# Cross-attention and routed-expert kernel: loop over groups unrolled, first group's attention in halves, a new instruction order on each engine

### Which function is being tuned?

```python
def reference(x, ctx, gate_w, w_gate, w_up, w_down, ws_gate, ws_up, ws_down):
    # x (16,128,128) f32, ctx (16,77,128) f32
    h = gelu(einsum('eth,efh->etf', layernorm(x), ctx))          # 77 context rows per batch row
    x = x + einsum('etf,efh->eth', h, ctx)
    t = layernorm(x).reshape(2048, 128)                           # 2048 tokens
    shared = silu(t @ ws_gate) * (t @ ws_up) @ ws_down            # M = 64
    scores = sigmoid(t @ gate_w.T)                                # 16 experts
    topk_w, topk_idx = top_k(scores, 2)
    topk_w = topk_w / (topk_w.sum(-1, keepdims=True) + 1e-20) * 2.5
    route = zeros((2048, 16)).at[arange(2048)[:, None], topk_idx].set(topk_w)
    g = einsum('th,ehm->etm', t, w_gate); u = einsum('th,ehm->etm', t, w_up)
    eo = einsum('etm,emh->eth', silu(g) * u, w_down)              # all 16 experts, dense
    return x + (einsum('te,eth->th', route, eo) + shared).reshape(x.shape)
```

### What was edited?

The loop is gone: every engine's work for all four groups is one written list, and each engine has a new order. Attention of group 0 goes in two halves of two rows each, and each half has PSUM banks of its own from the first transposes to the second layer norm. The layer norm of groups 2 and 3 is applied by ScalarE. The weights' first 256 columns are loaded, cast and subtracted apart from the rest, and ScalarE's casts of weights stand behind the first group's GELU. Gate and up products of the first slots stand ahead of the routing weights of group 0. Ring buffers now have `gated` 6 deep and `act` 4 deep, with waits for their release. The 0/1 spreading matrix is built on the chip by one GpSimd instruction from the identity; it was loaded. The number of dummy matmuls in the prologue goes from 24 to 14. The output transposes of a group use `pY`; they used `pA`.

```diff
+        t0_bank, t_bank = [pG[0], pG[1]], [None, pG[0], pG[1], pG[0]]
+        h0_bank, h_bank = [pU[0], pU[1]], [None, pU[0], pU[1], pU[0]]
+        o0_bank, o_bank = [pR[0], pY], [None, pR[1], pY, pY]
+        n0_bank = [pA, pR[0]]
@@ loads (sync)
-            sp.dma_start(wraw[:, 0], w_gate).then_inc(ld_w[0], 16)
+            sp.dma_start(wraw[:, 0, 0:W0], w_gate[:, 0:W0]).then_inc(ld_w0[0], 16)
+            sp.dma_start(wraw[:, 1, 0:W0], w_up[:, 0:W0]).then_inc(ld_w0[1], 16)
+            sp.dma_start(wraw[:, 0, W0:], w_gate[:, W0:]).then_inc(ld_w[0], 16)
-            sp.dma_start(spread16[:, :, :, :], spread01).then_inc(ld_spread, 16)
@@ gpsimd
-            for g in range(NG): ...   # ln1 scales
-            w_lo(shL[:, :], shraw[:, :], shH[:, :], 1)
-            ln2_scales(0, chain_before, True)
-            w_lo(wL[:, 0], wraw[:, 0], wH[:, 0], 2)
-            w_lo(wL[:, 1], wraw[:, 1], wH[:, 1], 3)
-            ln2_scales(1, chain_before + 1)
+            ln1_scales0(0)
+            ln1_scales0(1)
+            ln1_scales(1)
+            ln1_scales(2, with_bias=True)
+            ln1_scales(3, with_bias=True)
+            ln2_scales0(0)
+            ln2_scales0(1)
+            w_lo(shL[:, :], shraw[:, :], shH[:, :], W_SH)
+            w_lo(wL[:, 0, 0:W0], wraw[:, 0, 0:W0], wH[:, 0, 0:W0], W_G0)
+            w_lo(wL[:, 1, 0:W0], wraw[:, 1, 0:W0], wH[:, 1, 0:W0], W_U0)
+            w_lo(wL[:, 0, W0:], wraw[:, 0, W0:], wH[:, 0, W0:], W_G)
+            w_lo(wL[:, 1, W0:], wraw[:, 1, W0:], wH[:, 1, W0:], W_U)
+            sh_lo(0, wlo_ok, W_U)
+            spread_matrix()
+            w_lo(shdL[:, :], shd[:, :], shdH[:, :], W_SHD)
+            ln2_scales(1)
+            w_lo(wL[:, 2], wraw[:, 2], wH[:, 2], W_D)
+            act_lo(0)
+            x_lo(1)
...
+            def spread_matrix():
+                pool.tensor_tensor(spread[:, :, :, :].rearrange("p s a m -> p (s a) m"),
+                                   identf[:, 0:E].unsqueeze(2).to_broadcast([128, E, M]),
+                                   identf[:, E:2 * E].unsqueeze(2).to_broadcast([128, E, M]),
+                                   ALU.add).then_inc(spread_ok, 1)
@@ scalar
-            evac(0)
-            w_hi(shH[:, :], shraw[:, :], ld_sh)
-            w_hi(wH[:, 0], wraw[:, 0], ld_w[0])
-            gelu(0)
-            evac(1)
...
+            evac0(0)
+            evac0(1)
+            gelu0(0)
+            evac(1)
+            gelu0(1)
+            ln1_apply(2)
+            ln1_apply(3)
+            gelu(1)
+            w_hi(shH[:, :], shraw[:, :], ld_sh)
+            w_hi(wH[:, 0, 0:W0], wraw[:, 0, 0:W0], ld_w0[0])
+            w_hi(wH[:, 1, 0:W0], wraw[:, 1, 0:W0], ld_w0[1])
+            evac(2)
+            x_hi0(0)
+            x_hi0(1)
+            ln2_evac0(0)
+            ln2_evac0(1)
...
@@ vector
+            residual0(0)
+            ln2_stats(0, 2)
+            ln2_aggr(0, 2)
+            residual0(1)
+            ln2_stats(2, 4)
+            ln2_aggr(2, 4)
+            ln2_apply0(0)
+            ln2_apply0(1)
+            x_lo0(0)
+            x_lo0(1)
+            logit_bounds(0)
...
@@ tensor
-            with pe.Fori(0, NG - 1) as g:
-                slots(g, True)
-            slots(NG - 1, False)
+            keep_warm(12)
+            transposes0(0)
+            transposes0(1)
+            attend0(0)
+            transposes1(1)
+            attend0(1)
+            attend_out0(0)
+            attend_out0(1)
+            attend(1)
+            keep_warm(2)
+            transposes1(2)
+            ln2_transposes0(0)
+            ln2_transposes0(1)
+            attend(2)
+            transposes1(3)
+            logits(0)
+            shared(0, pU[1], W_SH)
+            attend_out(1)
+            attend_out(2)
+            gate(0, W_G0, W_G0)
+            gate(1)
+            attend(3)
+            gate(2, W_G, W_G)
+            gate(3)
+            up(0, W_U0, W_U0)
+            up(1)
+            attend_out(3)
+            up(2, W_U, W_U)
+            up(3)
+            gate(4)
+            route_transposes(0)
+            gate(5)
+            up(4)
+            up(5)
+            spread_route(0)
+            spread_route(1)
+            gate(6)
...
+            down(5)
+            route_transposes(1)
+            up(9)
...
```

More of the change, by code:

```diff
@@ L210, in xattn_moe_kernel, with n_ev, cols @@
         st_out = sem("st_out")
[L212 to L222, removed]
+        def n_ev(g, half=1):
+            return half + 1 if g == 0 else g + 2
+        def cols(half):
+            return slice(half * HT, (half + 1) * HT)
+        W_SH, W_G0, W_U0, W_G, W_U, W_SHD, W_D = 1, 2, 3, 4, 5, 6, 7
         block = es.enter_context(nc.Block())
@@ L255, in _ @@
[L255 to L258, removed]
+            sp.dma_start(wraw[:, 2], w_down).then_inc(ld_w[2], 16)
+            store(0, 4, 1)
+            store(4, 8, 2)
+            store(8, 12, 3)
+            store(12, 14, 4)
+            store(14, 16, 5)
             sp.wait_ge(st_out, 16 * (NG + 1))
@@ new lines, in _ @@
+            act_lo(11)
+            act_lo(12)
+            x_lo(2)
+            act_lo(13)
+            act_lo(14)
+            act_lo(15)
+            sh_lo(2, actL_ok, 16)
+            act_lo(16)
+            act_lo(17)
+            act_lo(18)
+            act_lo(19)
+            act_lo(20)
+            x_lo(3)
+            act_lo(21)
+            act_lo(22)
+            act_lo(23)
+            sh_lo(3, actL_ok, 24)
+            act_lo(24)
+            act_lo(25)
+            act_lo(26)
+            act_lo(27)
@@ L479, in _ @@
-            with a.Fori(0, NG - 1) as g:
-                slots(g, True)
-            slots(NG - 1, False)
+            silu(4)
+            silu(5)
+            ln2_apply(1, 0, 4)
+            act_hi(0)
+            silu(6)
+            ln2_evac(1)
+            x_hi(1)
+            act_hi(1)
+            act_hi(2)
+            act_hi(3)
+            logit_silus(1)
+            act_hi(4)
+            silu(7)
+            sh_silu_(1, pU[0])
+            act_hi(5)
+            silu(8)
+            sh_hi(1)
@@ new lines, in _ @@
+            ln2_apply(2, 0, 2)
+            ln2_apply(2, 2, 4)
+            route_evac(1)
+            silu(9)
+            act_hi(6)
+            act_hi(7)
+            silu(10)
+            ln2_evac(2)
+            act_hi(8)
+            silu(11)
+            act_hi(9)
+            y_copy(0)
+            x_hi(2)
+            silu(12)
+            logit_silus(2)
+            act_hi(10)
+            silu(13)
+            act_hi(11)
+            silu(14)
+            act_hi(12)
+            silu(15)
@@ new lines, in _ @@
+            sh_silu_(2, pU[0])
+            silu(16)
+            ln2_apply(3, 0, 2)
+            act_hi(13)
+            route_evac(2)
+            sh_hi(2)
+            silu(17)
+            act_hi(14)
+            ln2_apply(3, 2, 4)
+            act_hi(15)
+            silu(18)
+            ln2_evac(3)
+            act_hi(16)
+            silu(19)
+            y_copy(1)
+            act_hi(17)
+            x_hi(3)
+            silu(20)
+            logit_silus(3)
+            act_hi(18)
+            silu(21)
@@ new lines, in _ @@
+            act_hi(19)
+            silu(22)
+            act_hi(20)
+            silu(23)
+            act_hi(21)
+            sh_silu_(3, pU[0])
+            act_hi(22)
+            silu(24)
+            route_evac(3)
+            act_hi(23)
+            sh_hi(3)
+            silu(25)
+            y_copy(2)
+            silu(26)
+            act_hi(24)
+            silu(27)
+            act_hi(25)
+            silu(28)
+            act_hi(26)
+            silu(29)
+            act_hi(27)
+            silu(30)
@@ L538, in ln2_aggregate, with ln2_stats, ln2_aggr @@
-            def ln2_aggregate():
-                for b in range(GB):
+                v.tensor_tensor(sl, o_bank[g][:, :].rearrange("s (b h) -> s b h", h=H), sl, ALU.add).then_inc(x1_ok, 1)
+            def ln2_stats(b0, b1):
+                v.wait_ge(x1_ok, n_ev(b0 // GB, (b0 % GB) // 2 if b1 - b0 == 2 else 1))
+                for b in range(b0, b1):
+                    last = v.bn_stats(st2[:, b, :], xs[:, b, :])
+                chain(last)
+            def ln2_aggr(b0, b1):
+                for b in range(b0, b1):
@@ new lines, in apply_route, with last_out_add @@
+            def apply_route(n):
+                v.wait_ge(gated_ok, n + 1)
+                v.wait_ge(r_ps, n + 1)
+                if n >= FBUF:
+                    v.wait_ge(actL_ok, n - FBUF + 1)
+                v.tensor_tensor(act[:, n % FBUF], pR[n % 2][:, :], gated[:, n % GBUF], ALU.mult).then_inc(act_ok, 1)
+            def last_out_add(half):
+                g = NG - 1
+                for b in range(2 * half, 2 * half + 2):
+                    v.wait_ge(yt_ps, g + 1 + b)
+                    sl = xs[:, g * GB + b, :]
+                    last = v.tensor_tensor(sl, y_last[b][:, 0:H], sl, ALU.add)
+                last.then_inc(y_ok, 1)
@@ new lines, in _ @@
```

(328 more changed lines are left out.)

828 lines of the change are left out of this document (359 added, 469 removed).

### What does the profiler show before the change?

How to read it: one execution, slowest core, us unless ns; L and a number is a source line. 1 busy time by engine, 2 the same in 40 slices (tenths; PEclk the granted TensorE clock), 3 DMA queues, 4 the chain that set the end, 5 groups by cost and what they waited for, 6 DMA issues and landing times.

```text
span 128.5 us, 1998 instructions
## 1 busy us (share of the span) xinstructions
PE 111.8 (87%) x530; PEld 88.4 (69%) x532; DVE 91.8 (71%) x272; ACT 66.3 (52%) x122; POOL 71.5 (56%) x80
## 2 busy tenths in 40 slices
PE   6763794699979999969999995999999699999991
PEld 2232783697758888657788884878888478888881
DVE  2785279864997699772987898369799854975612
ACT  4022836362569735447775443778554364736310
POOL 5357259380509889428079873524987625474610
PEclk9999779856999999999999999999999999999999
DMA  3889950000000000000020000002000000200002
GB/s 75 259 259 325 235 156 9 0 5 0 0 0 0 0 3 0 5 5 0 0 82 0 0 0 0 0 0 82 0 0 0 0 0 0 82 0 0 0 0 82
DMA packets 3142, 5.33 MB, mean 42 GB/s; under 512 B 630, under 2 KB 1654, under 8 KB 3136
## 3 DMA queue, kind: packets, MB, share of 16 engines
q1 hardware_dynamic: 3136, 5.27, 13.9%
HBM read 4.22 MB, written 1.05 MB: 41 GB/s over the span
## 4 chain that ended last, share of the span: by engine, by line
PE 53%; DVE 21%; issue 13%; DMA 6%; SPq 3%; ACT 2%; DVEq 1%
DMA wraw<-in_w_gate 6%; PE pU L771 4%; PE pU L773 4%; PE pU L772 4%; PE pR L802 4%; PE pG L771 3%; PE pR L743 3%; PE pG L773 3%; PE pG L772 3%; PE pA L758 3%; DVE xn L500 3%; PE pY L819 3%; PE pY L820 3%; PE pY L826 3%; DVE rparts L598 3%
## 5 line engine op out<-in xcount | busy, mean ns | idle before, releaser
L326 POOL TENSOR_TENSOR actL<-act,actH 128x512 fp32r<-128x512 f32 x30 | 38.7, 1290 | 30.3 <-ACT actH L418 29.8
L609 DVE TENSOR_TENSOR gated<-pU,silu_s 128x512 f32<-128x512 f32 x32 | 22.0, 690 | 18.1 <-PE pU L773 10.5
L412 ACT ACTIVATE silu_s<-pG 128x512 f32<-128x512 f32 x32 | 19.1, 596 | 23.0 <-PE pG L773 23.0
L617 DVE TENSOR_TENSOR act<-pR,gated 128x512 f32<-128x512 f32 x32 | 21.6, 684 | 1.4 <-PE pR L802 0.7
L418 ACT CAST actH<-act 128x512 fp32r<-128x512 f32 x30 | 18.4, 615 | 0.5
L771 PE MATMUL pG<-xH,wH 128*128 (+1 forms) x32 | 13.0, 406 | 0.0
L802 PE MATMUL pR<-routeT,spread 128*128 128x512 f32 x32 | 12.6, 398 | 0.3 <-issue 0.3
L771 PE MATMUL pU<-xH,wH 128*128 (+1 forms) x32 | 12.8, 401 | 0.0
L773 PE MATMUL pG<-xH,wL 128*128 (+1 forms) x32 | 12.7, 396 | 0.0
L773 PE MATMUL pU<-xH,wL 128*128 (+1 forms) x32 | 12.6, 394 | 0.0
L772 PE MATMUL pG<-xL,wH 128*128 (+1 forms) x32 | 12.6, 394 | 0.0
(11 more groups left out here) (120 smaller groups left out, 217.0 us busy)
## 6 DMA issues: line engine op xcount, KB each, us to landing
xs<-in_x SPq DMA_DIRECT2D x3, 256.0 KB, 4.9
out_dram<-xs SPq DMA_DIRECT2D x3, 256.0 KB, 2.2
wraw<-in_w_gate SPq DMA_DIRECT2D x1, 512.0 KB, 7.2
wraw<-in_w_up SPq DMA_DIRECT2D x1, 512.0 KB, 12.8
wraw<-in_w_down SPq DMA_DIRECT2D x1, 512.0 KB, 11.7
csT<-in_ctx_t SPq DMA_DIRECT2D x1, 462.0 KB, 9.2
cs<-in_ctx_kv SPq DMA_DIRECT2D x1, 462.0 KB
xs<-in_x SPq DMA_DIRECT2D x2, 128.0 KB, 2.7
```

The source lines that it names most:

```text
L326: pool.tensor_tensor(actL[:, i], act[:, i], actH[:, i].bitcast(f32), ALU.subtract).then_inc(actL_ok, 1)
L412: a.activation(silu_s[:, i], pG[i][:, :], ACT.Silu).then_inc(silu_ok, 1)
L609: v.tensor_tensor(gated[:, (k - 1) % GBUF], pU[i][:, :], silu_s[:, i], ALU.mult).then_inc(gated_ok, 1)
L617: v.tensor_tensor(act[:, j], pR[i][:, :], gated[:, (k - 1) % GBUF], ALU.mult).then_inc(act_ok, 1)
```

### What were the times without the change?

| what | us |
|---|---|
| median of three runs (lowest, highest) | 131.31 (129.7, 131.51) |
| time of the profiled execution | 130.31 |
| its span in the profile | 128.5 |
| TensorE matmuls busy | 111.8 (87%) |
| VectorE busy | 91.8 (71%) |
| ScalarE busy | 66.3 (52%) |
| GpSimd busy | 71.5 (56%) |

### Faster or slower?

Faster: a run takes 9.5% less time than it did.

The kernel takes 118.37 us (median of 4 runs, 117.78 to 118.47) where the kernel before takes 130.57 us beside it: ratio 0.9055, 95% interval 0.8968 to 0.9141. The profiled execution took 118.47 us, its span is 116.7 us, where it was 128.5 us.

A forecast was written before the change was run, and what follows sets the result against it. TensorE was taken to bound the loop, with 22.29 us of matmuls in a 23.65 us pass. Terms 3 + 5 + 5.6 - 3 gave about 10.6 us off; forecast 120.5 us, range 115 to 127 us.

The forecast's parts named there:

- loop passes: waits for the routing weights: Loop: more products ahead of TensorE's 1.36 us wait per pass can return about 4 us over three passes, 3 counted.
- first spread of routing weights starts earlier: Prologue: group 0's routing matmuls, started at 37.25 us before, were expected at about 32 us, 5 us sooner.
- 24 product matmuls done ahead of it: Group 0: 39 product matmuls done before its routing matmuls instead of 15; 24 of 0.233 us, 5.6 us less behind them.
- paid back: lower clock, crossings: About 2 us lost to TensorE's lower clock among gaps with fewer dummy matmuls, 1 us to misjudged crossings between four fixed orders.
- tail behind the last matmul: End of the kernel: the 3.6 us from 124.87 us to the end of the span stays.
- The first attention output: Prologue: with the GELU ahead of ScalarE's gate-weight cast, and in halves, it should start near 9.5 us instead of 13.78 us.
- The collision of VectorE with GpSimd's subtractions: Prologue: VectorE's four applications, stretched to 4.12 us beside 4.66 us of GpSimd subtractions; mostly goes, as subtractions stand behind the scales.
- GpSimd's in-order scales: Prologue: scales for groups 2 and 3 hold back the second layer norm; first transposes near 17 us, 21.2 us before.

### Why was the prediction right in the total and wrong in three of its terms?

The measured time, 118.37 us, lies 2 us below the forecast 120.5 us and inside its range. The terms do not fare as well as the total: their errors are up to 4 us each and cancel, so that the total came out this close is luck. (131.3 less the sum of 10.6 is 120.7; the forecast was 120.5.) The span of the profiled execution fell by 11.8 us. It divides so:

| part | forecast | measured |
|---|---|---|
| loop passes: waits for the routing weights (measured: all behind the first spread but the 24 matmuls) | 3 | 5.2 (3.9 with the loop written out alone, 1.3 more in the changed kernel) |
| first spread of routing weights starts earlier | 5 | 1.0 |
| 24 product matmuls done ahead of it | 5.6 | 5.6 |
| paid back: lower clock, crossings | -3 | 0 seen |
| tail behind the last matmul | 0 | 0 |
| sum | 10.6 | 11.8 |

The 3.9 us are the stretch from the first spread to the last output matmul, 87.6 us before and 83.7 us with the loop written out alone; less the 5.6 us of the moved matmuls that leaves 78.1 us, and the changed kernel has 76.8 us, 1.3 us less. Of the 5.2 us, 4.1 us are TensorE's idle time in three waits of 1.36 us (with the loop written out alone 0.2 us was left of each, in the changed kernel nothing), and about 0.7 us is that the four transposes behind each such wait take 0.66 us, where they take 0.44 us without one. Some 0.4 us is not assigned.

**The main cause in two parts.** About half of the gain is the loop's end, and most of that is VectorE's loop. With nothing changed but the loop written out on all engines, the kernel took 125.1 us instead of 130.48 us (span 122.3 instead of 127.1 us at equal clock, 4.8 us less); with only VectorE's loop written out it took 124.94 us instead of 128.9 us at the same mean clock, and a pass fell from 23.65 to 22.5 us. The other half is work that no longer waits for the routing weights of group 0: with those 24 matmuls put back behind the routing, the changed kernel took 124.14 us instead of 118.37 us, 4.6 us more at equal clock. The two were measured in different kernels and need not add; they come to 9.4 of the 10.6 us found at equal clock. The other parts of the change (attention in halves, the split weight loads, the deeper ring, the spreading matrix, the banks) were not run alone.

**Failed step: why TensorE waited in the loop.** The prediction read the 1.36 us wait in each pass as a matter of order, and expected it to return because more products stand ahead of it. The wait was named rightly, its cause was not. With the loop kept and the routing transposes six matmuls later in TensorE's order, the wait only moved to the next thing that VectorE delivers (4.2 us in three waits) and the kernel took 131.72 us beside 130.48 us. VectorE itself was late, for two reasons that add up to the 1.2 us by which writing the loop out shortened each wait:

- A gap before VectorE's product `gated`, which waits on counts that depend on the pass: VectorE stood idle for 0.60 us there in the first pass and 0.34 us in the next two, with instructions of its sequencer in between, and for 0.02 us with the loop written out.
- The instruction behind it, `rparts` (128x64), which makes the routing weights that TensorE waits for. It took 0.81 us in the first pass and 1.07 us in the next two, since it started 0.3 to 0.5 us behind a 1.26 us GpSimd subtraction, and it ended 0.08 us after that one each time. With the loop written out it starts 0.04 us ahead of the subtraction and takes 0.21 us.

VectorE was only 18.29 us busy in a pass of 23.65 us, and yet its serial routing chain, stretched in these two ways, ended last. The share of "issue" in the chain that ended last hinted at it, 13% before and 3% with the loop written out; I had read past it. How much of a gap is the register's value and how much the loop's own bookkeeping was not separated, and no run took away the GpSimd collision in the loop alone.

**Failed step: the first spread 5 us sooner.** It was 1.0 us sooner in the profiled executions. With the old prologue it started at 35.4 and 36.3 us when the clock granted in the first 36 us was 0.91, at 37.25 us at 0.86 and at 37.9 us at 0.81; after, at 0.91, it starts at 36.2 us. So at equal clock it is no sooner at all, though 24 matmuls more are done by then.

The main reason is in the forecast itself: it counted the spread 5 us sooner and, on top, 24 more matmuls ahead of it, as if the two did not touch. They use the same time. With the 24 matmuls put back behind the routing, the new prologue started the first spread at 33.19 us (granted clock 0.90, and ScalarE's copy of the transposed routing weights moved ahead as well), 4.1 us sooner than before (2.2 to 3.1 us sooner than the old prologue at 0.91) and near the 32 us that I had forecast. With them ahead TensorE works without a pause from 32.77 us to the spread at 36.23 us, and nine of them stand between the routing transposes and the spread. So 3.0 us of the earlier start were spent on the 24 matmuls.

Three smaller things held the spread too. Those behind 21 us are bounded: TensorE was idle for only 1.1 us in all between there and the spread.

- The first attention output starts at 12.05 us, where I had said 9.5 us. TensorE's list has group 1's transposes ahead of it, and those waited 1.6 us for VectorE, which had itself waited for a transfer of x; then TensorE ran at half clock (0.51 from 9 to 16 us). In the kernel before, moving ScalarE's casts behind the first GELU and nothing else brought this output from 13.8 to 11.4 us, and the time from 130.48 to 128.83 us; at equal clock its gain was between 0.5 and 1.7 us.
- The collision of VectorE with GpSimd's subtractions did not mostly go, as I had said. It moved from the second layer norm onto the logits. GpSimd's timeline of the kernel after, and VectorE's:

```profile
21.95 1.81 POOL L299 TENSOR_TENSOR wL<-wraw,wH 128x768 fp32r<-128x768 f32 x1 [3.51 <-ACT wH L410]
24.93 1.83 POOL L299 TENSOR_TENSOR wL<-wraw,wH 128x768 fp32r<-128x768 f32 x1 [1.17 <-ACT wH L410]
```

```profile
21.98 1.86 DVE L689 TENSOR_TENSOR logit_c<-near,logit 128x64 f32<-128x64 f32 x1
...
25.66 1.18 DVE L697 TENSOR_TENSOR score<-logit_silu,logit_r 128x64 f32<-128x64 f32 x1
```

  Both VectorE instructions end within 0.1 us of the GpSimd instruction beside them (23.84 and 23.76, 26.84 and 26.76), and take 0.23 us elsewhere. With the subtractions cut into six pieces each they took 0.51 and 0.22 us, and the first spread started 1.0 us earlier, with no difference in the time shown (117.68 us). The Trainium skill (page "SBUF — State Buffer", section "SBUF: two separate sides") calls the port pair that the two engines share an exclusive lock, held for a whole instruction while the loser fully blocks; these rows agree.
- The last GELU stands among the SiLUs in ScalarE's list, which costs two more table loads. ScalarE's timeline of the kernel after:

```profile
25.92 1.28 ACT L405 ACT_TABLE_LOAD   x1
27.22 0.59 ACT L405 ACTIVATE gel<-pU 77x512 f32<-77x512 f32 x1
...
30.73 1.28 ACT L461 ACT_TABLE_LOAD   x1 [1.01 <-DVE gated L739]
32.02 1.09 ACT L461 ACTIVATE silu_s<-pG 128x512 f32<-128x512 f32 x2
```

  The second one is on the chain: TensorE's gate product at 32.77 us waits 0.4 us for that SiLU, and the routing transposes stand behind it. The Trainium skill (page "ScalarE: Activation LUTs", section "What ACT_TABLE_LOAD costs") gives 1283 ns for the load itself, which agrees, and adds about 1380 ns of drain, which these rows do not show: the SiLU before the first load ends at 25.91 us, the load runs from 25.92 to 27.20 us and the GELU starts at 27.22 us. Undoing this was not tried.

I had also said that GpSimd's in-order scales would hold back the second layer norm. Its first transposes were at 16.60 us, near the 17 us that I gave, but not for that reason: GpSimd waited for VectorE there.

**Held in its size: 24 matmuls, 5.6 us.** The trace has 373 matmuls from the first spread on, where it was 397: exactly 24 fewer. They fill time in which TensorE has little else: with them put back behind the routing it waited 3.0 us for the routing weights and 1.4 us longer for the last GELU. Their net worth is 4.6 us at equal clock, less than the 5.6 us, because they also hold the spread back.

**Failed step: 3 us paid back.** Nothing of it is seen in the sum. TensorE did run at the lower clock early on, 0.51 from 9 to 16 us with 14 dummy matmuls instead of 24, but at 1.00 from 16 us on, where it was 0.79 from 16 to 36 us before. Over the first 36 us this gives 0.91, not below the 0.86 of before, and kernels with the old prologue had 0.81 to 0.91. Behind 36 us TensorE is busy in 76.00 of 76.00 us, so four fixed orders cross without a wait that shows. What the dummy matmuls are worth was not tried.

### What carries over to other kernels?

An engine that is 77% busy can still be the one that ends last, if what it does is a serial chain: before laying a wait to the order of the waiting engine, look at the idle gaps and at stretched instructions of the engine that delivers, and test it by writing out that engine's loop alone. When work is moved ahead of a wait, do not count both the work and an earlier end of the wait: the work takes the time. Here 5.6 us of matmuls were moved, 3.0 us of the earlier start went into them, and 4.6 us were gained at equal clock. When two engines collide, moving one of them only helps if nothing urgent stands at the new place.

### What did the runs show that I had not expected?

VectorE's loop cost 1.2 us of a pass of 23.65 us, and all of that disappears with the loop on that engine alone. In the first pass half of it is a gap of 0.60 us between two instructions, where it is 0.02 us without the loop; the other half is a 0.21 us instruction that the gaps had pushed behind a GpSimd subtraction and that took 0.81 us there. In the later passes the collision is the larger part (1.07 instead of 0.22 us). In the prologue the same thing is larger still: a small VectorE instruction of 0.23 us (128x64) takes 1.87 us when a GpSimd instruction of 1.81 us starts just ahead of it.
